# Local layers: the order of v, weighing and the up products, the path of the recurrent projections, two norms' banks and the bias offsets

## The chip, the cores and the metric

The kernel runs on one core of a Trainium2 chip. The metric is the device time of one execution in microseconds (us). The core's engines are TensorE (PE, matrix products into the PSUM banks), ScalarE (ACT, functions by table), VectorE (DVE), GpSimd (POOL) and SyncE (SP, which issues the DMAs). Each works through its own instructions in the order written; between engines semaphores are raised by `then_inc` and waited for by `wait_ge`.

## The reference, cut to what matters

The whole computation is in fp32, with D = 128 features. Here it stands with the kernel's shapes, B = 4 sequences of T = 512 tokens:

```python
x = x + 0.5 * mix_ffn(layernorm(x))            # not touched
x = x + t5_attention(layernorm(x))             # not touched
x = x + 0.5 * mix_ffn(layernorm(x))            # not touched
x = x + 0.5 * local_layers(layernorm(x))       # first pass
x = x + min_gru(layernorm(x))                  # between the passes
x = x + 0.5 * local_layers(layernorm(x))       # second pass, same weights

def _layer(x, wqkv, qs, ksc, wo, lg, lb, w1, b1, w2, b2):    # local_layers: twice, l = 0, 1
    h = shift_token(x)
    q, k, v = split(h @ wqkv)                  # 8 heads of 64
    q, k = l2norm(q) * qs, l2norm(k) * ksc
    q, k = rotary_xpos(q, k)
    o = local_attention(q, k, v)               # windows of 64, each sees itself and the one before
    x = x + o @ wo
    h = layernorm(shift_token(x)) * lg + lb
    a, g = split(h @ w1 + b1)                  # 341 each, padded to 384
    return x + (a * gelu(g)) @ w2 + b2

def min_gru(x, Wz, bz, Wh, bh, gamma, beta):   # a scan in logarithms over T; plainly written:
    z = sigmoid(x @ Wz + bz)
    g = where(x @ Wh + bh >= 0, x @ Wh + bh + 0.5, sigmoid(x @ Wh + bh))
    h[t] = (1 - z[t]) * h[t-1] + z[t] * g[t]
    return layernorm(h) * gamma + beta + x
```

The kernel takes the gain `lg` into the norm's scaling. The shift `lb` it multiplies by w1 once and adds to the bias: `b1 + lb @ w1`. This sum is the "offset" that the change touches.

## The kernel before, in words

Up to 449 us run the parts that are not touched. What remains is the local stage (class `LocalLayers`), written as one software pipeline of 66 slots. Two passes of two layers over 4 sequences of 4 tiles of 128 tokens give 64 tiles; tile n has its scores masked and exponentiated in slot n (slot n + 1 from tile 32 on). In a slot PE works for five tiles at once:

- `project_qk` (L1322, L1323) for two tiles ahead, into the banks LA_QK, and `project_v` (L1332), into bank LA_V;
- `turn` (L1396): transposes the weights of attention of the last tile into the banks LA_PT;
- `project_out` (L1424) for the tile before it;
- `turn_qk` (L1354): transposes q and k of the next tile into LA_PT, which ACT copies out (`copy_qk`, L1654); then ACT copies v out (`copy_v`, L1636);
- `weigh` (L1417): weights times v for the last tile; `score` (L1384): scores of the next tile into LA_S.

Each four tiles (a group: one sequence in one layer) are followed by a feed-forward block in three slots: the norm (L1438, L1442), the "up" slot and the "down" slot (L1460). In an up slot PE makes three gate products and three value products (`up`, L1454; 384 hidden features in three blocks). ACT loads another function table (L1748), takes three gelus of the gate products (`gelu`, L1694) and loads the first table again (L1756). A value product goes to the bank of its own gate product and so waits for that gelu. DVE then multiplies (`gate`, L1878). The three banks are the two of the scores and LA_V: so the third gate product waits for `copy_v`, and `score` waits for the first two gatings. Up slots are 7, 11, 15, 19, 23, 27, 31, 35, 40, 44, 48, 52, 56, 60 and 64.

The recurrence (`SlotGru`) of sequence b lies in slots 25 + 4b to 29 + 4b (the last two a slot later for b = 3): the norm before; two projections (`project`, L1015) into LA_PT, where ACT copies the first (`copy_gate`, L1025) and DVE splits the second in a positive and a negative part (`split`, L1030, L1031) and adds up x (L1033), at the end of the slot; the gates; the scan and the centring of the norm of the state ("middle"); and of the norm after it ("after"). The two norms (`SlotNorm`: centre L964, vary L968, square L972, logarithm L976, exponential L978, scale L983 or L985) use LA_PT too, so `turn` and `turn_qk` wait for them (`wait_gru_read`).

`offsets` (L927) makes `lb @ w1` in slot 5 with 12 products of one column each; DVE adds the bias (L945).

## Time and profile before

| | |
|---|---|
| runs | 1178.09, 1178.32, 1181.03 us; median 1178.32 |
| profiled execution | 1175.85 us, its span 1174.1 us |
| PE busy | 1128.7 us, 96% |
| DVE, ACT busy | 913.1 us and 919.7 us, 78% each |
| POOL busy | 618.5 us, 53% |
| mean granted clock of PE | 0.999 |

The span runs from the first to the last instruction of the profiled execution. An fp32 product shows as two records (passes) in the trace, so "x2" is one product of 512 columns. A product's end is modelled: its 1.02 us or so overlap with the next, and the time it takes from its neighbours is the distance between two starts. In a timeline row the bracket at the end is the engine's idle time before the group and what ended it.

### The profile page before, as it was taken

How to read it: one execution, taken by the hardware profiler on the slowest of the kernel's cores; microseconds unless marked ns; L12 is line 12 of the kernel's file. 1: busy time of each engine (PE TensorE's matmuls, PEld its weight loads, DVE VectorE, ACT ScalarE, POOL GpSimd, SP SyncE). 2: the span in 40 equal slices, each digit the busy share in tenths (PEclk: the TensorE clock that was granted, in tenths of full speed). 3: DMA queues.
4: the chain of work that ended last, by engine and by line, in shares of the span. 5: the costliest groups of instructions: out<-in, count | busy, mean ns of one | idle time of the engine just before them, and what ended most of it. 6: DMA issues, size and time to landing. Idle time of an engine off the chain costs nothing.

```text
span 1174.1 us, 39847 instructions
## 1 busy us (share of the span) xinstructions
PE 1128.7 (96%) x15754; PEld 688.9 (59%) x15754; DVE 913.1 (78%) x2423; ACT 919.7 (78%) x2451; POOL 618.5 (53%) x406
## 2 busy tenths in 40 slices
PE   8899999999999998999999999988999899999997
PEld 3355655655565553676666666555556566666664
DVE  4798988998999878887777777767887777777763
ACT  5877877777778777887788787876778877878874
POOL 4466666665656545664555455333454454645540
PEclk9999999999999999999999999999999999999999
DMA  7411111111111123111121011011010111111110
GB/s 269 172 39 40 57 40 57 40 57 40 50 46 50 46 85 91 53 34 42 24 47 42 20 41 33 19 33 37 15 41 20 42 33 29 42 42 29 33 42 19
DMA packets 30361, 58.31 MB, mean 50 GB/s; under 512 B 5680, under 2 KB 7152, under 8 KB 30176
## 3 DMA queue, kind: packets, MB, share of 16 engines
q1 hardware_dynamic: 30176, 55.77, 17.5%
q8 instruction: 125, 2.05, 0.8%
q14 instruction: 60, 0.49, 0.1%
HBM read 15.32 MB, written 1.11 MB: 14 GB/s over the span
## 4 chain that ended last, share of the span: by engine, by line
PE 83%; ACT 7%; issue 4%; DVE 3%; DMA 2%; POOL 1%; SPq 1%; ACTq 0%; POOLq 0%; DVEq 0%
PE ps L312 11%; PE ps L289 10%; PE ps L1454 6%; PE ps L1417 5%; PE ps L1384 5%; PE ps L1354 5%; PE ps L1322 4%; PE ps L1332 4%; PE ps L1424 4%; PE ps L1396 4%; PE ps L1323 3%; PE ps L1460 3%; PE ps L322 3%; ACT arena L1662 2%; PE ps L273 2%
## 5 line engine op out<-in xcount | busy, mean ns | idle before, releaser
L241 POOL TENSOR_TENSOR arena<-arena 128x1024 f32<-128x1024 f32 x128 | 241.1, 1893 | 148.8 <-DVE arena L520 148.7
L416 ACT ACTIVATE arena<-arena 128x512 f32<-128x512 f32 x256 | 182.4, 714 | 78.1 <-DVE arena L506 77.7
L1264 POOL TENSOR_TENSOR arena<-arena 128x1024 f32<-128x1024 f32 x64 | 121.4, 1897 | 230.4 <-DVE arena L1840 230.4
L1662 ACT ACTIVATE arena<-arena 128x128 f32<-128x128 f32 x512 | 198.3, 390 | 30.4 <-DVE arena L1832 29.9
L506 DVE CUSTOM_DVE_ANT_0 arena<-ps,arena 128x512 f32<-128x512 f32 x256 | 164.2, 688 | 26.9 <-PE ps L289 24.5
L1832 DVE CUSTOM_DVE_ANT_0 arena<-ps,near,arena 128x128 f32<-128x128 f32 x512 | 144.4, 346 | 33.8 <-PE ps L1384 33.7
L516 DVE STREAM_TRANSPOSE arena<-arena 128x1024 f32<-128x1024 f32 x128 | 157.8, 1234 | 1.1 <-POOL arena L241 0.9
L312 PEld LDWEIGHTS ps<-arena 32*64 32x64 f32 x8192 | 119.4, 130 | 55.2 <-issue 52.3
L1271 POOL TENSOR_TENSOR arena<-arena 128x1024 f32<-128x1024 f32 x64 | 151.0, 2360 | 0.1
L312 PE MATMUL ps<-arena 32*64 32x128 f32 x8192 | 136.4, 274 | 5.0 <-issue 3.9
L289 PE MATMUL ps<-arena 64*128 64x512 f32 x512 | 137.5, 629 | 2.0 <-DVE arena L506 1.4
L1662 ACT ACTIVATION_READ_ACCUMULATOR arena<-arena 128x1 f32 x512 | 96.9, 189 | 0.0
L1417 PEld LDWEIGHTS ps<-arena 128*64 128x64 f32 x2048 | 64.9, 138 | 44.4 <-issue 44.4
L1277 POOL TENSOR_TENSOR arena<-arena 128x512 f32<-128x512 f32 x64 | 67.7, 1058 | 43.5 <-ACT arena L1645 36.8
L1454 PE MATMUL ps<-arena 128*128 128x512 f32 x180 | 84.0, 602 | 0.8 <-DVE arena L1832 0.6
L1815 DVE TENSOR_TENSOR arena<-ps,arena 128x1024 f32<-128x1024 f32 x64 | 77.7, 1215 | 4.4 <-POOL arena L1271 2.2
L1396 PEld LDWEIGHTS ps<-consts,arena 128*128 128x128 f32 x512 | 59.6, 140 | 35.7 <-issue 35.6
L1805 DVE TENSOR_REDUCE arena<-arena 128x16 f32<-128x1024 f32 x64 | 77.4, 1209 | 0.0
L1636 ACT ACTIVATE arena<-ps 128x512 f32<-128x512 f32 x64 | 37.7, 588 | 49.4 <-PE ps L1332 49.4
L1824 DVE TENSOR_TENSOR arena<-ps,arena 128x1024 f32<-128x1024 f32 x64 | 75.2, 1175 | 1.4 <-ACT arena L1629 1.4
L1384 PEld LDWEIGHTS ps<-arena 64*64 64x64 f32 x2048 | 55.6, 133 | 33.2 <-issue 29.6
L1354 PE MATMUL ps<-consts,arena 128*128 128x128 f32 x512 | 68.0, 276 | 7.2 <-POOL arena L1277 4.2
(161 smaller groups left out, 2150.0 us busy)
## 6 DMA issues: line engine op xcount, KB each, us to landing
arena<-arena SPq DMA_DIRECT2D x127, 128.0 KB, 2.4
arena<-arena SPq DMA_DIRECT2D x64, 192.0 KB, 2.6
arena<-rel_rows SPq DMA_DIRECT2D x16, 448.0 KB, 9.2
arena<-arena SPq DMA_DIRECT2D x64, 64.0 KB, 2.1
arena<-y SPq DMA_DIRECT2D x30, 128.0 KB, 2.3
arena<-arena SPq DMA_DIRECT2D x15, 127.8 KB, 2.4
arena<-in_wqkv SPq DMA_DIRECT2D x2, 768.0 KB, 5.0
x<-in_x SPq DMA_DIRECT2D x4, 256.0 KB, 4.7
```

The source lines that it names most:

```text
L241: nc.gpsimd.tensor_tensor(e, e, scale, ALU.mult).then_inc(self.normed, 1)
L289: nc.tensor.matmul(ps[:, T5_S + i, :], self.q[rows, u % 2, qt * P:(qt + 1) * P], self.kk[rows, u % 2, :], start=True, stop=True).then_inc( ...
L312: last = nc.tensor.matmul(ps[cols, T5_W + a, 0:P], self.v[rows, u % 3, (a - c) % self.GROUPS, c // self.GROUPS, cols], self.pt[rows, u % 2 ...
L416: nc.scalar.activation(self.e[:, r % 3, i, :], self.neg[:, i, :], ACT.Exp, bias=self.nmax[:, i:i + 1], scale=-1.0, accum_out=self.sums[:, ...
L506: nc.vector.tensor_tensor_reduce(out=self.neg[:, i, :], in0=ps[:, T5_S + i, :], in1=self.bias_all[:, 2 * (u % PAIRS) + h, at:at + T], scal ...
L516: nc.vector.transpose(self.pt[:, u % 2 * 2:u % 2 * 2 + 2, qt, :], self.e[:, r % 3, 2 * s:2 * s + 2, :]).then_inc(self.turned, 1)
L1271: nc.gpsimd.tensor_tensor(flat(self.rot), flat(self.cosp), flat(self.sinp), ALU.add).then_inc(self.rotated, 1)
L1354: last = nc.tensor.transpose(ps[:, LA_PT + j // 4, j % 4 * P:(j % 4 + 1) * P], pair, k.ident)
L1417: last = nc.tensor.matmul(O[j * DK:(j + 1) * DK, hp * P + half * WIN:hp * P + (half + 1) * WIN], self.v[:, 2 * i + half, h * DK:(h + 1) * ...
L1454: nc.tensor.matmul(ps[:, self.UP[c], :], w.w1[:, g // B % DEPTH, a, c * P:(c + 1) * P], self.hn, start=True, stop=True).then_inc(self.gate ...
L1662: nc.scalar.activation(self.e[:, s, h, :], self.neg[:, h, :], ACT.Exp, bias=self.nmax[:, h:h + 1], scale=-1.0, accum_out=self.sums[:, s, h ...
L1832: nc.vector.tensor_tensor_reduce(out=self.neg[:, h, :], in0=ps[:, LA_S + h % 2, h // 2 * P:(h // 2 + 1) * P], in1=k.near[:, min(n % NT, 1) ...
```

## The change

1. In an up slot PE's `project_v` for the tile two ahead stands before `turn_qk`, where a tile ahead exists. The order "three gates, `weigh`, three values" becomes "three gates, two values, `weigh`, last value". ACT's order there is the same.
2. ACT copies both projections of the recurrence out of PSUM (`copy_projected`); DVE splits the copy on SBUF, one slot later, behind the rotation of that slot.
3. The norms of the recurrence get other banks: the centred values of "middle" and "after" in LA_PT + 1 and the variances in LA_PT; "after" of the first sequence uses the q/k banks. `turn` and `turn_qk` wait for the first bank's reader ahead of their first half and for the second's ahead of their second half. For the first sequence DVE scales after all masks.
4. The offsets are made as rows: 4 products of 384 columns, a copy by DVE, and in the next slot three transposes; DVE then adds the bias.

PE, an up slot (the second), before; `project_v` is L1332, `turn_qk` L1354, the up products L1454, `weigh` L1417, `score` L1384:

```order
L1424 MATMUL ps<-arena 128x128 x4
L1354 MATMUL ps<-consts,arena 128x128 x8
L1332 MATMUL ps<-arena 128x512
L1454 MATMUL ps<-arena 128x512 x3
L1417 MATMUL ps<-arena 64x64 x16
L1454 MATMUL ps<-arena 128x512 x3
L1384 MATMUL ps<-arena 64x128 x16
```

The same place after; the lines are in the same order of names L1449, L1356, L1379, L1485, L1442, L1409:

```order
L1449 MATMUL ps<-arena 128x128 x4
L1356 MATMUL ps<-arena 128x512
L1379 MATMUL ps<-consts,arena 128x128 x8
L1485 MATMUL ps<-arena 128x512 x5
L1442 MATMUL ps<-arena 64x64 x16
L1485 MATMUL ps<-arena 128x512
L1409 MATMUL ps<-arena 64x128 x16
```

(`project_out`, `project_v`, `turn_qk`, up products, `weigh`, up product, `score`.) `project_v` moved up by one, and two value products moved ahead of `weigh`.

DVE, from the end of the first sequence's projection slot on, before; L1030, L1031 and L1033 are the split and the sum, the rows behind them the masks:

```order
L1863 SCALAR_TENSOR_TENSOR arena<-ps,vec,arena 128x512
L1805 TENSOR_REDUCE arena<-arena 128x16
L1030 TENSOR_SCALAR arena<-ps,vec 128x512
L1031 TENSOR_SCALAR arena<-ps,vec 128x512
L1033 SCALAR_TENSOR_TENSOR x<-x,vec,y 128x512
L1832 ISA arena<-ps,near,arena 128x128
```

After, in the slot behind it, from the last mask on; L1050, L1052 and L1054 are now the split and the sum:

```order
L1874 ISA arena<-ps,near,arena 128x128
L1888 COPY arena<-ps 128x512
L1857 TENSOR_TENSOR arena<-ps,arena 128x1024
L1050 TENSOR_SCALAR arena<-arena,vec 128x512
L1052 TENSOR_SCALAR arena<-arena,vec 128x512
L1054 SCALAR_TENSOR_TENSOR x<-x,vec,y 128x512
L1900 TENSOR_TENSOR arena<-ps,y 128x128
L1882 RECIPROCAL arena<-arena 128x8
```

The three operations moved behind the eight masks, the copy of the turned block (L1888) and the first rotation (L1857), and the splits read SBUF instead of PSUM.

```diff
--- before.py
+++ after.py
@@ -922,11 +923,17 @@
...
         for l in range(DEPTH):
-            for j in range(2 * HB):
-                at = P + 2 * HB * l + j
-                last = nc.tensor.matmul(k.ps[:, LA_O, at:at + 1], self.w1[:, l, j // HB, j % HB * P:(j % HB + 1) * P],
-                                        k.vcol(C_LNB + l), start=True, stop=True)
+            for a in range(2):
+                at = P // 4 * (2 * l + a)
+                last = nc.tensor.matmul(k.ps[at:at + 1, LA_O, P:P + HIDP], k.vcol(C_LNB + l), self.w1[:, l, a, :], start=True, stop=True)
         last.then_inc(self.offset_made, 1)
+
+    def turn_offsets(self, pe):
+        k, nc = self.k, self.k.nc
+        pe.wait_ge(self.offset_copied, 1)
+        for j in range(HB):
+            last = nc.tensor.transpose(k.ps[:, LA_O, (j + 1) * P:(j + 2) * P], self.offset_rows[:, j * P:(j + 1) * P], k.ident)
+        last.then_inc(self.offset_turned, 1)
 
...
@@ -938,20 +945,26 @@
...
 
+    def copy_offsets(self, dve):
+        k, nc = self.k, self.k.nc
+        dve.wait_ge(self.offset_made, 1)
+        nc.vector.tensor_copy(self.offset_rows, k.ps[:, LA_O, P:P + HIDP]).then_inc(self.offset_copied, 1)
+
     def add_offsets(self, dve):
         k, nc = self.k, self.k.nc
-        dve.wait_ge(self.offset_made, 1)
+        dve.wait_ge(self.offset_turned, 1)
         n = 2 * HB * DEPTH
-        nc.vector.tensor_tensor(self.b1.rearrange("p l c -> p (l c)"), k.ps[:, LA_O, P:P + n], k.vec[:, C_B1:C_B1 + n],
-                                ALU.add).then_inc(self.b1_made, 1)
+        turned = k.ps[:, LA_O, P:P + HIDP].rearrange("p (j q c) -> p q j c", j=HB, q=2 * DEPTH)[:, :, :, 0]
+        nc.vector.tensor_tensor(self.b1.rearrange("p l (a j) -> p (l a) j", a=2), turned,
+                                k.vec[:, C_B1:C_B1 + n].rearrange("p (q j) -> p q j", j=HB), ALU.add).then_inc(self.b1_made, 1)
 
...
 
-    def __init__(self, k, name, bank, sq, rstd, src, dst, gate, gain=None, eps=LN_EPS, last_bank=None):
+    def __init__(self, k, name, bank, spare, sq, rstd, src, dst, gate, gain=None, eps=LN_EPS, first=None, last=None):
         self.k, self.sq, self.rstd, self.src, self.dst, self.gate, self.gain = k, sq, rstd, src, dst, gate, gain
-        self.banks = (bank,) * (B - 1) + (bank if last_bank is None else last_bank,)
+        self.banks = ((bank, spare) if first is None else first,) + ((bank, spare),) * (B - 2) + ((bank, spare) if last is None else last,)
         self.eps = eps
...
@@ -959,30 +972,33 @@
...
+    def is_logged(self, b):
+        return self.logged, b + 1
...
     def centre(self, pe, b):
...
-        self.k.nc.tensor.matmul(self.k.ps[:, self.banks[b], :], self.k.centre, self.src(b), start=True, stop=True).then_inc(self.centred, 1)
+        self.k.nc.tensor.matmul(self.k.ps[:, self.banks[b][0], :], self.k.centre, self.src(b), start=True, stop=True).then_inc(self.centred, 1)
...
-        self.k.nc.tensor.matmul(self.k.ps[:, self.banks[b] + 1, :], self.k.average, self.sq, start=True, stop=True).then_inc(self.varied, 1)
+        self.k.nc.tensor.matmul(self.k.ps[:, self.banks[b][1], :], self.k.average, self.sq, start=True, stop=True).then_inc(self.varied, 1)
...
@@ -1000,10 +1016,10 @@
...
         x, y = (lambda b: k.x[:, b, :]), (lambda b: k.y[:, b, 1:PADT])
-        self.before = SlotNorm(k, "gru_before", LA_S, sq, rstd, x, y, gate)
-        self.middle = SlotNorm(k, "gru_middle", LA_PT, own_sq, own_rstd, lambda b: self.state, lambda b: self.normed,
+        self.before = SlotNorm(k, "gru_before", LA_S, LA_S + 1, sq, rstd, x, y, gate)
+        self.middle = SlotNorm(k, "gru_middle", LA_PT + 1, LA_PT, own_sq, own_rstd, lambda b: self.state, lambda b: self.normed,
                                lambda b: (self.scanned, b + 1), gain=k.vcol(C_GAMMA), eps=4 * LN_EPS)
-        self.after = SlotNorm(k, "gru_after", LA_PT, own_sq, own_rstd, x, y, lambda b: (self.done, b + 1), last_bank=LA_S)
+        self.after = SlotNorm(k, "gru_after", LA_PT + 1, LA_PT, own_sq, own_rstd, x, y, lambda b: (self.done, b + 1), first=(LA_QK, LA_QK + 1), last=(LA_S, LA_S + 1))
 
...
@@ -1014,28 +1030,33 @@
...
 
-    def wait_projected_read(self, pe, b):
-        pe.wait_ge(self.copied, b + 1)
-        pe.wait_ge(self.split_made, 2 * b + 2)
-
-    def copy_gate(self, act, b):
-        act.wait_ge(self.projected, 2 * b + 1)
+    def wait_projected_read(self, pe, b, second):
+        if second:
+            pe.wait_ge(self.copied, 2 * b + 2)
+        else:
+            pe.wait_ge(self.copied, 2 * b + 1)
+
+    def copy_projected(self, act, b):
         if b >= 1:
             act.wait_ge(self.opened, 3 * b)
-        self.k.nc.scalar.activation(self.z, self.k.ps[:, LA_PT, :], ACT.Copy).then_inc(self.copied, 1)
+            act.wait_ge(self.steps, 2 * b)
+        for j, to in enumerate((self.z, self.low)):
+            act.wait_ge(self.projected, 2 * b + j + 1)
+            self.k.nc.scalar.activation(to, self.k.ps[:, LA_PT + j, :], ACT.Copy).then_inc(self.copied, 1)
 
...
         k, nc = self.k, self.k.nc
-        dve.wait_ge(self.projected, 2 * b + 2)
-        nc.vector.tensor_scalar(self.pos, k.ps[:, LA_PT + 1, :], k.vcol(C_BHP), 0.5, ALU.add, ALU.max).then_inc(self.split_made, 1)
-        nc.vector.tensor_scalar(self.low, k.ps[:, LA_PT + 1, :], k.vcol(C_BH), 0.0, ALU.add, ALU.min).then_inc(self.split_made, 1)
+        dve.wait_ge(self.copied, 2 * b + 2)
+        nc.vector.tensor_scalar(self.pos, self.low, k.vcol(C_BHP), 0.5, ALU.add, ALU.max).then_inc(self.split_made, 1)
+        dve.wait_ge(self.split_made, 2 * b + 1)
+        nc.vector.tensor_scalar(self.low, self.low, k.vcol(C_BH), 0.0, ALU.add, ALU.min).then_inc(self.split_made, 1)
         dve.wait_ge(*self.before.is_ready(b))
...
         k, nc = self.k, self.k.nc
-        act.wait_ge(self.copied, b + 1)
+        act.wait_ge(self.copied, 2 * b + 2)
         act.wait_ge(self.split_made, 2 * b + 2)
...
@@ -1106,6 +1127,7 @@
+        weights.offset_rows = self.hidden[:, 0, 0:HIDP]
@@ -1318,6 +1340,8 @@
...
+            if self.gru_in(self.slot_of(n) - 4, 5) == 0:
+                pe.wait_ge(*self.gru.after.is_ready(0))
...
@@ -1331,25 +1355,26 @@
...
 
-        def wait_gru_read(slot):
+        def wait_gru_read(slot, second):
             b = self.gru_in(slot, 2)
             if b is not None:
-                self.gru.wait_projected_read(pe, b)
+                self.gru.wait_projected_read(pe, b, second)
             b = self.gru_in(slot, 4)
             if b is not None:
-                pe.wait_ge(*self.gru.middle.is_ready(b))
+                pe.wait_ge(*(self.gru.middle.is_ready(b) if second else self.gru.middle.is_logged(b)))
             b = self.gru_in(slot, 5)
-            if b is not None and b < B - 1:
-                pe.wait_ge(*self.gru.after.is_ready(b))
+            if b is not None and 0 < b < B - 1:
+                pe.wait_ge(*(self.gru.after.is_ready(b) if second else self.gru.after.is_logged(b)))
 
...
                 pe.wait_ge(self.pt_first, self.last_to(self.slot_of(n) - 2) + 1)
-            wait_gru_read(self.slot_of(n) - 2)
+            wait_gru_read(self.slot_of(n) - 2, False)
             for j in range(self.HEADS // 2):
...
                     pe.wait_ge(self.pt_second, self.last_to(self.slot_of(n) - 2) + 1)
+                    wait_gru_read(self.slot_of(n) - 2, True)
                 pair = self.rot[:, 2 * j:2 * j + 2, :].rearrange("p a d -> p (a d)")
...
@@ -1388,8 +1413,8 @@
...
-            wait_gru_read(self.slot_of(n))
...
+                wait_gru_read(self.slot_of(n), g == 1)
...
@@ -1431,6 +1456,12 @@
...
+
+        def wait_projected_read(slot):
+            made = self.last_to(slot + 2) + 1
+            pe.wait_ge(self.squared, made)
+            pe.wait_ge(self.cos_made, made)
+            pe.wait_ge(self.sin_made, made)
...
@@ -1496,10 +1527,15 @@
...
                 w.offsets(pe)
+            if early == NT:
+                w.turn_offsets(pe)
             if norm is not None:
...
                 self.gru.before.vary(pe, first)
+            early_v = ahead is not None and not ends and downs is None and (ups is not None)
+            if early_v:
+                project_v(ahead)
             if after is not None:
...
@@ -1507,20 +1543,23 @@
...
                 down(downs)
-            elif ahead is not None and not ends:
+            elif ahead is not None and not ends and not early_v:
                 project_v(ahead)
...
             if ups is not None:
-                for c in range(HB):
-                    up(ups, slot, c, 1)
-            if last is not None:
+                up(ups, slot, 0, 1)
+                up(ups, slot, 1, 1)
+                up(ups, slot, 2, 1)
+                up(ups, slot, 0, 0)
+                up(ups, slot, 1, 0)
                 weigh(last)
-            if downs is not None and ahead is not None:
-                project_v(ahead)
-            if ups is not None:
-                for c in range(HB):
-                    up(ups, slot, c, 0)
+                up(ups, slot, 2, 0)
+            else:
+                if last is not None:
+                    weigh(last)
+                if downs is not None and ahead is not None:
+                    project_v(ahead)
             if project is not None:
...
@@ -1528,7 +1567,10 @@
...
-                wait_turned_read(slot)
+                if final:
+                    wait_turned_read(slot)
+                else:
+                    wait_projected_read(slot)
...
@@ -1755,7 +1797,7 @@
...
-                self.gru.copy_gate(act, project)
+                self.gru.copy_projected(act, project)
...
@@ -1912,23 +1954,30 @@
...
             middle_ends, final_ends = self.gru_in(slot - 1, 4), self.gru_in(slot - 1, 5)
+            split = self.gru_in(slot - 1, 2)
             if n is not None:
...
                 self.gru.middle.scale(dve, middle_ends)
-            if final_ends is not None and final_ends < B - 1:
+            if final_ends is not None and 0 < final_ends < B - 1:
                 self.gru.after.scale(dve, final_ends)
...
                     mask(n, h)
+            if final_ends == 0:
+                self.gru.after.scale(dve, final_ends)
             if middle_ends is not None:
...
                 rotate_cos(ahead)
+            if split is not None:
+                self.gru.split(dve, split)
             if early == NT - 1:
+                w.copy_offsets(dve)
+            if early == NT:
                 w.add_offsets(dve)
...
@@ -1958,8 +2007,6 @@
...
-            if project is not None:
-                self.gru.split(dve, project)
...
```

## Rows read from the trace of the kernel before

**Rows 1.** The page's busy times; the local stage as one stretch (us, busy by engine, clock).
```profile
PE 1128.7 (96%) x15754; PEld 688.9 (59%) x15754; DVE 913.1 (78%) x2423; ACT 919.7 (78%) x2451; POOL 618.5 (53%) x406
...
449.00:1174.00 725.00, 691.91 (x6490) 440.37 (x6490) 531.99 (x1557) 573.32 (x1665) 353.52 (x258) 1.00 0.16 36
```

**Rows 2.** Timeline of PE, an up slot: start, duration, engine, line, operation.
```profile
565.64 1.06 PE L1354 MATMUL ps<-consts,arena 128*128 128x128 f32 x8
566.54 1.02 PE L1332 MATMUL ps<-arena 128*128 128x512 f32 x2
567.40 2.74 PE L1454 MATMUL ps<-arena 128*128 128x512 f32 x6
570.07 1.15 PE L1417 MATMUL ps<-arena 128*64 128x64 f32 x32
571.15 2.84 PE L1454 MATMUL ps<-arena 128*128 128x512 f32 x6
574.08 1.10 PE L1384 MATMUL ps<-arena 64*64 64x128 f32 x32
```

**Rows 3.** ACT and DVE in that slot; all gelus (ns, least, median, most).
```profile
566.93 1.01 ACT L1654 ACTIVATE arena<-ps 128x1024 f32<-128x1024 f32 x1
...
568.44 1.28 ACT L1748 ACT_TABLE_LOAD   x1
569.74 1.84 ACT L1694 ACTIVATE arena<-ps,arena 128x512 f32<-128x512 f32 x3
...
572.32 2.47 DVE L1878 SCALAR_TENSOR_TENSOR arena<-ps,arena 128x512 f32<-128x512 f32 x3 [2.83 <-PE ps L1454]
...
L1694 ACT ACTIVATE arena<-ps,arena x45: 678/687/689, 528.5 to 1147.4; 128x512 f32<-128x512 f32 x45
```

**Rows 4.** Timelines of PE and ACT, two places with waits, slots 31 and 32.
```profile
785.73 1.12 PE L1454 MATMUL ps<-arena 128*128 128x512 f32 x2 [0.23 <-ACT arena L1636]
786.78 1.15 PE L1417 MATMUL ps<-arena 128*64 128x64 f32 x32
...
794.42 1.06 PE L1354 MATMUL ps<-consts,arena 128*128 128x128 f32 x8 [0.23 <-ACT arena L1669]
...
795.52 1.02 ACT L1654 ACTIVATE arena<-ps 128x1024 f32<-128x1024 f32 x1 [1.25 <-PE ps L1354]
```

**Rows 5.** Timelines, the first sequence's projection slot and the next.
```profile
728.18 1.10 PE L1384 MATMUL ps<-arena 64*64 64x128 f32 x32
...
733.80 1.06 PE L1354 MATMUL ps<-consts,arena 128*128 128x128 f32 x8 [0.83 <-issue]
...
728.29 0.75 DVE L1030 TENSOR_SCALAR arena<-ps,vec 128x512 f32<-128x512 f32 x1 [1.31 <-PE ps L1015]
...
730.27 0.34 DVE L1832 CUSTOM_DVE_ANT_0 arena<-ps,near,arena 128x128 f32<-128x128 f32 x1
...
730.66 0.40 ACT L1662 ACTIVATE arena<-arena 128x128 f32<-128x128 f32 x1 [1.80 <-DVE arena L1832]
```

**Rows 6.** PE's norm product in slot 39; a split-like operation on SBUF.
```profile
879.21 1.10 PE L1438 MATMUL ps<-arena,consts 128*128 128x512 f32 x2 [1.20 <-DVE arena L1832]
...
1161.39 0.41 DVE L1977 TENSOR_SCALAR arena<-arena,vec 128x384 f32<-128x384 f32 x1
```

**Rows 7.** PE and ACT around the first sequence's final norm, slots 29 and 30.
```profile
764.40 1.12 PE L964 MATMUL ps<-x,consts 128*128 128x512 f32 x2 [0.51 <-ACT arena L1654]
...
769.89 1.06 PE L1396 MATMUL ps<-consts,arena 128*128 128x128 f32 x8 [2.28 <-DVE y L983]
...
771.99 0.60 ACT L1679 ACTIVATE arena<-ps 128x512 f32<-128x512 f32 x1 [0.71 <-PE ps L1438]
```

**Rows 8.** PE, the offsets in slot 5.
```profile
504.66 2.74 PE L927 MATMUL ps<-vec,arena 128*128 128x1 f32 x24
```

**Rows 9.** PE near the end: a wait for a DMA; the four us behind it.
```profile
1133.18 1.12 PE L1438 MATMUL ps<-arena,consts 128*128 128x512 f32 x2 [1.88 <-DMA arena<-arena]
...
1134.00:1138.00 4.00, 4.00 (x16) 2.72 (x15) 0.49 (x2) 2.67 (x10) 1.22 (x1) 0.57 0.05 14
```

More of the change, by code:

```diff
@@ L905, in __init__ @@
         self.tabled, self.offset_made, self.b1_made = (k.sem(f"local_{n}") for n in ("tabled", "offset_made", "b1_made"))
+        self.offset_copied, self.offset_turned = k.sem("local_offset_copied"), k.sem("local_offset_turned")
     def load(self, sp, l):
@@ L982, in scale @@
         if self.gain is None:
-            self.k.nc.vector.tensor_tensor(self.dst(b), self.k.ps[:, self.banks[b], :], self.rstd, ALU.mult).then_inc(self.ready, 1)
+            self.k.nc.vector.tensor_tensor(self.dst(b), self.k.ps[:, self.banks[b][0], :], self.rstd, ALU.mult).then_inc(self.ready, 1)
         else:
-            self.k.nc.vector.scalar_tensor_tensor(out=self.dst(b), in0=self.k.ps[:, self.banks[b], :], scalar=self.gain, in1=self.rstd,
+            self.k.nc.vector.scalar_tensor_tensor(out=self.dst(b), in0=self.k.ps[:, self.banks[b][0], :], scalar=self.gain, in1=self.rstd,
                                                   op0=ALU.mult, op1=ALU.mult).then_inc(self.ready, 1)
```

4 lines of the change are left out of this document (2 added, 2 removed).

## The prediction

> **What bounds the kernel now.** I read the page first: TensorE (PE) is busy for 96% of the span, VectorE (DVE) and ScalarE (ACT) for 78% each, and the granted clock is at its upper level (2.4 GHz) nearly throughout [rows 1]. The change touches only the local stage, so next I read the busy time by stretch: from 449 us to the end PE works 691.91 of 725.00 us [rows 1]. All waits of PE there come to 33 us, so a new order on PE can cost as easily as gain. Then the list of waits: PE's longest single one is 2.28 us, for a norm of the recurrence [rows 7]. Last the timeline of one slot with feed-forward "up" products, engine by engine.
>
> In such a slot (the one at 565 us; there are 15, as 45 gelus in threes [rows 3] say, and the ten that lie clear of the recurrence repeat it) PE goes without a gap: `turn_qk` at 565.64, `project_v` 566.54, three gate products 567.40, `weigh` 570.07, three value products 571.15, the next `score` at 574.08, so 8.44 us from `turn_qk` to `score` [rows 2]. The three value products take 2.93 us where the three gate products take 2.67: their last 0.2 to 0.3 is `score` waiting for DVE to free its banks (its gating, L1878, from 572.32) [rows 2, 3]. On ACT a chain runs beside it: copy of q and k (L1654) 566.93, behind it the copy of v, table load 568.44, gelus from 569.74, the first finished at 569.74 + 0.69 = 570.43 [rows 3]. The first value product needs that gelu. It has 0.7 us in hand, and only because `weigh` stands between.
>
> **Part 1: v first, and weighing among the value products.** Two things move on PE in an up slot. `project_v` comes ahead of `turn_qk`, though ACT still copies q and k before v; and `weigh` no longer stands between the gate and the value products but ahead of the last value product.
>
> Step by step from the plain slot. `project_v` occupies 567.40 - 566.54 = 0.86, so `turn_qk` starts 0.86 later, 566.50, and ends 1.06 later, 567.56. ACT starts a copy 0.04 after such an end (794.42 + 1.06 = 795.48, copy at 795.52 [rows 4]), thus at 567.60 and not 566.93: 0.67 late. All behind it on ACT is in order and has no slack, so the first gelu ends at 570.43 + 0.67 = 571.10. With as much again (0.05) for PE to see the result, the first value product starts at 571.15. That is where it starts today; but now `weigh` has not been done. PE stands still from about 570.07 to 571.15.
>
> From 571.15: first product after a wait 1.05 (785.73 to 786.78 [rows 4]), second 0.86, `weigh` 1.08 (570.07 to 571.15 [rows 2]), third 0.86 to 0.96: 3.85 to 3.95, against 2.93 today. The wait for DVE is gone in that, since the first two banks are freed during `weigh`. So 0.92 to 1.02 a slot; I take 0.97. The third gate product needs the copy of v, which now ends by 568.44 and then by 569.11, when it is due at 569.12: no cost. This holds for 12 slots: the ten, the one behind the recurrence's last projection, and the last of all, which has no `project_v` but whose first gelu also ends only where `weigh` now ends. 12 x 0.97 = **+11.6 us**. Bounds: no gap at all leaves 12 x -0.26 = -3.1; 12 x 1.1 = 13.2 if restarting after the wait costs a little more.
>
> The three other up slots lie in the recurrence. In two of them `turn_qk` already stands 0.83 and 0.94 us for ACT today (the first in rows 5); `project_v` now fills that hole, `turn_qk` starts where it did, and 8.55 us follow (566.50 to 575.05) in place of 8.44: +0.1 and 0.0. The third has no `turn_qk`; its ACT chain gains what part 2 gives and PE ends about as before: -0.2 with the next slot's wait. Sum -0.1.
>
> **Part 2: projections copied by ACT, split by DVE a slot later.** Four slots, one for each sequence. Today DVE's two splits and a sum (728.29 to 730.27) stand ahead of the masks, though `score` ended at 729.28; masks, exponentials and ACT's copy of the turned block all come about 0.9 late, and `turn_qk` waits 0.83 [rows 5]. Afterwards the masks start at once; ACT carries one more copy of 0.6 (it has 1.80 idle just there [rows 5]), so its exponentials gain 0.75 to 0.95. In three sequences this gain is already spent above (the holes that `project_v` fills). In the fourth the masks hold back the feed-forward norm's first product for 1.20 us [rows 6]; the `score` behind it comes up to 1.3 earlier, if the split, now behind the rotation, doesn't make DVE late with that norm's scaling, for which `score` waits. With the splits at 0.75 each as from PSUM [rows 5] I count DVE 0.5 late there and the gain is 0.8; by the nearest row of such an operation on SBUF, 0.41 for 384 columns [rows 6], the two are some 0.5 shorter and the gain 1.3. I take **-1.3**; cover gone altogether: 0.
>
> That 0.41 is where a rule helps: the Trainium skill, "VectorE: DVE Perf Modes", section "Mode 2×_2P", says that an operation with a single tensor operand in SBUF can use both read ports and give two fp32 results a cycle, and one from PSUM cannot. By it the later split is cheaper, by the 1x rate it is not; the trace agrees with the rule (0.41 for 384 columns from SBUF, 0.75 for 512 from PSUM).
>
> **Part 3: norms in other banks.** The first sequence's final norm goes to the q/k banks, which are free there. Today its centring waits for the copy of q and k, 0.51 and a restart [rows 7]: -0.6. And `turn` waits 2.28 for the norm's scaling on DVE [rows 7]; that goes, but the next thing is late: the exponentials on ACT wait for the same inversion. What comes earlier is only ACT's square of the feed-forward norm, which waits 0.71 for PE today [rows 7], and with it the chain to the next projection, 0.8 with the restart. Together **-1.45** (bounds -0.6 and -2.9). The split waits of the other norms (first half on the logarithm, second on the result) release waits that end no idle time today: 0.
>
> **Part 4: offset rows.** 24 thin passes fill some 2.6 us [rows 8]. Four products of 384 columns take 384/512 of 0.86 each: 2.6. Three transposes come on top at 0.11 (8 in 0.90 [rows 2]): +0.33. DVE's copy of 384 columns is hidden by `turn_qk` and `project_v`. **+0.3** (0 to 0.9).
>
> **Sum.** 11.6 - 0.1 - 1.3 - 1.45 + 0.3 = +9.1 us. The profiled execution took 1175.85 us (span 1174.1); 1184.9 follows for it. The median of the runs shown is 2.5 us above, 1178.32, and the forecast for the median is **1187.4 us**.
>
> **The rivals.** *A, no change:* ACT starts its chain as today, because the modelled end of `turn_qk` is later than its true one, or the exponentials ahead of the copy slip into the gap; then a slot costs only 570.43 + 0.05 + 3.90 - 574.08 = 0.30, 12 x 0.30 = 3.6, and with -2.6 of the rest the kernel ends 1.1 us later: 1179.4. For it: today the copy starts when the exponentials end, not when `turn_qk` does. Against: there is a copy that starts 0.04 after the turn when ACT has nothing else [rows 4]. 7%.
>
> *B, faster:* the first gelu is in time altogether. The point from which it decides is a gelu ending by 570.0, a full 1.1 us before what I work out. Then the wait of `score` for DVE goes in 15 slots (-0.26 each, -3.9), the 0.83 and 0.94 holes close (-1.8), parts 2 to 4 give -2.5: -8.2, 1170.1. For it: the new order does give DVE its time. Against: a table load of 1.28 us on ACT which nothing shortens [rows 3]. 8%.
>
> *C, the clock:* after a wait of 1.88 us for a DMA the granted clock is 0.57 over the 4 us from 1134 [rows 9], mostly its lower level (1.2 GHz): 4 x 0.43 = 1.7 us lost. The new gaps of 1.1 us in 14 slots could do this: 14 x 1.7 = 24 more, 1211. Against: the 2.28 us wait is followed by a transposing group at its usual 1.06 [rows 7]. The Trainium skill, "TensorE: Matmul & The Clock Gate", section "What's actually happening", lets idle time halve the clock; by it shorter gaps in a busy stretch should do nothing. The trace shows one wait with a fall and a longer one without. 4%.
>
> **How the numbers follow.** The forecast has 81%, with a range of its own of 1182 to 1191. A has 7, B 8, C 4. The range that should hold eight of ten is 1181.0 to 1192.0: the low end has the slot at 0.6 and part 3 at its best, the high end the slot at 1.1, part 2 without gain, and 2 us by which medians of three differ (1178.09 to 1181.03 here). What this measurement can tell from no change is about 0.3%, 3.5 us. Faster 0.08 (B); same 0.08 (A and the lowest edge of the forecast); slower 0.84.
>
> **What would show it.** In a plain up slot of the new profile: a wait of PE of about 1.1 us ahead of the first value product, ended by a gelu, 13 or 14 times; `turn_qk` to ACT's copy with nothing between; no wait of ACT's copy on anything but the turn; DVE's gates done before `score`. In part 2 no splits ahead of masks and no 1.20 wait; in part 3 `turn` without the 2.28. Wrong if value products start within 0.3 us of the last gate product, or if the stretch from the end of `project_out` to `score` in such a slot stays at 8.4 us and does not grow to 9.4.

## The result and the profile after

The changed kernel took 1185.36 us (median of 11 runs, 1180.12 to 1189.67), the kernel before 1178.90 (11 runs, 1174.06 to 1184.77). The ratio is 1.0051, with a 95% interval of 1.0031 to 1.0070: 6.0 us slower (3.7 to 8.3). The forecast of 1187.4 us was 2.0 above what was measured, its difference of 9.1 us 3.1 above.

The profiled execution took 1187.26 us with a span of 1185.5. First the busy times on its page (engine, us, share, instructions), to be read against [rows 1], and the page's row for the up products:

```profile
PE 1133.5 (96%) x15741; PEld 685.0 (58%) x15741; DVE 911.1 (77%) x2424; ACT 923.8 (78%) x2455; POOL 616.8 (52%) x406
...
L1485 PE MATMUL ps<-arena 128*128 128x512 f32 x180 | 89.8, 618 | 13.3 <-ACT arena L1736 12.7
```

The busy shares hardly moved. The second row holds the change: PE now stands still for 13.3 us ahead of up products, 12.7 of them for a gelu (L1736). The list of PE's waits from 440 to 1190 us (us in total, times, longest) says in its first row how often:

```profile
PE ps L1485 <- ACT arena L1736: 12.7, 15, 0.9
```

Once in each of the 15 up slots, 0.88 in the plain ones and 0.46 in slot 31. The timelines of PE and ACT in the slot of [rows 2, 3] (start, duration, engine, line, operation, idle time before and who ended it):

```profile
567.06 1.02 PE L1356 MATMUL ps<-arena 128*128 128x512 f32 x2
567.92 1.04 PE L1379 MATMUL ps<-consts,arena 128*128 128x128 f32 x8
568.80 2.89 PE L1485 MATMUL ps<-arena 128*128 128x512 f32 x6
572.56 1.98 PE L1485 MATMUL ps<-arena 128*128 128x512 f32 x4 [0.88 <-ACT arena L1736]
574.48 1.15 PE L1442 MATMUL ps<-arena 128*64 128x64 f32 x32
575.56 1.13 PE L1485 MATMUL ps<-arena 128*128 128x512 f32 x2
576.62 1.10 PE L1409 MATMUL ps<-arena 64*64 64x128 f32 x32
...
569.00 1.02 ACT L1696 ACTIVATE arena<-ps 128x1024 f32<-128x1024 f32 x1 [0.41 <-PE ps L1379]
569.92 0.59 ACT L1678 ACTIVATE arena<-ps 128x512 f32<-128x512 f32 x1
570.53 1.28 ACT L1790 ACT_TABLE_LOAD   x1
571.82 1.84 ACT L1736 ACTIVATE arena<-ps,arena 128x512 f32<-128x512 f32 x3
```

Read it from ACT. Its copy of q and k (L1696) used to follow the exponentials without a pause; now it waits 0.41 us for `turn_qk` (L1379), which stands behind `project_v` (L1356) on PE and ends at 568.96. Everything behind it on ACT is in order, so the first gelu ends at 571.82 + 0.69 = 572.51, and PE starts the value product at 572.56. By the profile the gates ended 0.88 before. `weigh` (L1442), which used to fill that time, now stands behind two value products.

**Where the time went, slot by slot.** I measured each slot of the local stage from the start of one `score` to the start of the next, in the profiled execution of each kernel. In most slots these lengths repeat to 0.01 us between executions wherever the work is the same, so they show the difference much more sharply than the total. Slots 10, 22, 26, 47 and 51 don't: there PE waits for a DMA that lands sooner or later from one execution to the next, and the length varies by 0.4 to 1.4. Nor do 43 and 63, where the clock falls in some executions. (In us; "old order" to "best" are experiments told below.)

```
slot                        before  after  old    weigh  v      gelus  part 1  best
                                           order  only   only   first  alone
5 (offsets)                 10.16   8.89   8.87   8.89   8.91   8.91   10.17   8.88
plain up slot, ten of them  13.18  14.17  13.18  13.64  13.18  12.88   14.17  12.88
26 (waits for a DMA)        12.21  12.06  12.43  12.28  12.36  12.43   12.47  12.10
27 (up, in the recurrence)  14.05  14.17  13.13  13.63  13.18  12.88   14.55  12.88
28 (down, behind it)        11.30  11.32  11.31  11.32  11.74  11.54   11.32  11.54
29                          11.92  11.36  11.36  11.36  11.36  11.37   11.92  11.37
30 (its norm)               12.69  11.87  11.87  11.88  11.87  11.86   12.69  11.86
31 and 32 (up)              22.85  22.77  22.06  22.77  22.06  22.79   23.68  22.05
35 (up, in the recurrence)  14.16  14.17  13.14  13.64  13.18  12.88   14.66  12.88
39 (fourth split)           10.75   9.53   9.54   9.53   9.54   9.53   10.75   9.53
43 (norm of the recurrence) 10.77  12.43  10.77  10.77  10.77  12.46   10.77  10.77
44 (up)                     13.43  14.18  13.33  13.77  13.18  12.88   14.17  12.88
```

(The plain slots are 7, 11, 15, 19, 23, 40, 48, 52, 56 and 60; slot 40 has 13.33 with the old order and 13.78 with weigh only.) The last up slot, 64, has no `score` behind it; from the last `score` to the first down product it takes 13.01 in place of 11.85.

After minus before: part 1 is 10 x 0.99 + 0.75 + 1.16 = +11.8 us in twelve slots and +0.1 in the other three; part 2 is -1.2 in slot 39; part 3 is -0.56 - 0.82 = -1.4; part 4 is -1.27 in slot 5 and +0.25 in slot 6. Sum +8.2. The 0.15 by which slot 26 is shorter is not in it: PE's wait for a DMA there is 0.58 us in place of 0.72, and "gelus first" and "best", which do the same work in that slot, differ by more (12.43 and 12.10). The spans of the two profiled executions differ by 11.4. What is left is not of the change's making as far as these traces show: 1.7 us are gone before the local stage starts (first `score` at 463.44, against 461.75), and 1.66 in slot 43, where TensorE's clock fell; the slots with an uneven DMA give 0.9 back, slot 63 adds 0.3, and 0.4 is hundredths of many slots and the end. Two windows (us, busy by engine, granted clock, DMA share, GB/s) and the PE rows ahead of them, after:

```profile
926.35 1.10 PE L1409 MATMUL ps<-arena 64*64 64x128 f32 x32 [1.08 <-DVE y L999]
928.25 2.08 PE L1346 MATMUL ps<-arena 128*128 128x512 f32 x2 [0.80 <-DVE arena L1913]
...
928.00:930.00 2.00, 1.75 (x2) 0.84 (x3) 1.97 (x14) 1.38 (x7) 0.00 (x0) 0.55 0.75 169
930.00:932.00 2.00, 2.00 (x4) 0.86 (x3) 0.49 (x4) 0.33 (x3) 0.00 (x0) 0.59 0.00 0
```

and the same two waits in the kernel before, with the stretch behind them:

```profile
922.35 1.10 PE L1384 MATMUL ps<-arena 64*64 64x128 f32 x32 [1.08 <-DVE y L983]
924.25 1.13 PE L1322 MATMUL ps<-arena 128*128 128x512 f32 x2 [0.80 <-DVE arena L1871]
...
925.00:927.00 2.00, 2.00 (x6) 0.78 (x5) 1.49 (x12) 2.00 (x9) 0.00 (x0) 1.00 0.29 69
```

The waits are equal to the hundredth, 1.08 and 0.80. Once the clock is mostly at its lower level of 1.2 GHz over the next 4 us (0.55 and 0.59) and `project_qk`'s first product (two passes) takes 2.08 in place of 1.13; once it stays at 2.4 GHz. A difference between two single executions holds such falls on one side or the other, which is why medians and slot lengths are compared from here on.

### The profile page after: what moved, and what is told of

The parts are those of the page before. It is cut to its first block, busy times and chain, and to the rows that moved or that the text cites. A ratio compares the mean times of both kernels' runs of the same rounds, so it can differ in the third digit from the quotient of the medians.

```text
span 1185.5 us, 39841 instructions
## 1 busy us (share of the span) xinstructions
PE 1133.5 (96%) x15741; PEld 685.0 (58%) x15741; DVE 911.1 (77%) x2424; ACT 923.8 (78%) x2455; POOL 616.8 (52%) x406
## 4 chain that ended last, share of the span: by engine, by line
PE 80%; ACT 8%; issue 5%; DVE 2%; POOL 1%; DMA 1%; SPq 1%; ACTq 0%; DVEq 0%; POOLq 0%
PE ps L312 11%; PE ps L289 10%; PE ps L1442 5%; PE ps L1409 5%; PE ps L1346 5%; PE ps L1379 4%; PE ps L1449 4%; PE ps L1356 4%; PE ps L1485 4%; PE ps L1421 4%; PE ps L1347 4%; PE ps L1491 3%; PE ps L322 3%; ACT arena L1704 2%; PE ps L260 2%
## 5 line engine op out<-in xcount | busy, mean ns | idle before, releaser
L1485 PE MATMUL ps<-arena 128*128 128x512 f32 x180 | 89.8, 618 | 13.3 <-ACT arena L1736 12.7
L1442 PEld LDWEIGHTS ps<-arena 128*64 128x64 f32 x2048 | 64.9, 138 | 44.4 <-issue 44.4
L1857 DVE TENSOR_TENSOR arena<-ps,arena 128x1024 f32<-128x1024 f32 x64 | 77.8, 1215 | 3.9 <-POOL arena L1293 2.2
L1920 DVE SCALAR_TENSOR_TENSOR arena<-ps,arena 128x512 f32<-128x512 f32 x45 | 33.8, 751 | 57.6 <-PE ps L1485 56.0
L1346 PE MATMUL ps<-arena 128*128 128x512 f32 x128 | 72.2, 646 | 2.0 <-DVE arena L1857 0.9
```

The lines of the kernel that those rows point to most:

```text
L1346: nc.tensor.matmul(ps[:, LA_QK, :], tokens, w.wqkv[:, l, 0, :], start=True, stop=True)
L1442: last = nc.tensor.matmul(O[j * DK:(j + 1) * DK, hp * P + half * WIN:hp * P + (half + 1) * WIN], self.v[:, 2 * i + half, h * DK:(h + 1) * ...
L1485: nc.tensor.matmul(ps[:, self.UP[c], :], w.w1[:, g // B % DEPTH, a, c * P:(c + 1) * P], self.hn, start=True, stop=True).then_inc(self.gate ...
```

## The experiments

Each ran beside the kernel before on the same chip: the first four where that kernel took 1178.90 us, the other four on another chip where it took 1176.76. My theory: an up slot is longer because two edits spend the same 0.7 us, the lateness of the first gelu that `weigh` used to cover. One edit delays the gelu, the other takes the cover away. The rivals: one of the two costs it all; the other parts do; or it is the clock in the new gaps.

**The change without part 1.** The up slots in the old order, all else as changed.

```diff
-            early_v = ahead is not None and not ends and downs is None and (ups is not None)
+            early_v = False
...
                 up(ups, slot, 2, 1)
+                weigh(last)
                 up(ups, slot, 0, 0)
                 up(ups, slot, 1, 0)
-                weigh(last)
                 up(ups, slot, 2, 0)
```

> The changed kernel with PE's up slots in the order of before (turn_qk, project_v, three gates, weigh, three values); parts 2 to 4 stay. Theory (the first gelu is late, and only the up slots cost): an up slot clear of the recurrence is 13.18 us again, the loss of 0.99 in 12 slots goes, and what is left are the gains of parts 2 to 4 with the two holes in front of turn_qk closed: 6 us faster than before, about 1173, and 14 us faster than the changed kernel by the slots. Rival (the gap is only where another cost shows, for example the clock or the new banks' waits): the time stays within 3 us of the changed kernel.

Measured: 1169.71 us (1167.38 to 1175.07) against 1178.90, ratio 0.9938 (0.9916 to 0.9959), 7.3 us faster than before by the ratio. Plain up slots are back at 13.18. So part 1 carries the whole loss, and parts 2 to 4 are a gain. They gain more than the -2.5 of my sum for two reasons. The offsets gave -1.0 where I had +0.3. And the up slots in the recurrence are shorter now: 27 and 35 fall to 13.13 and 13.14, and 31 with 32 by 0.79, a gain that part 1 had eaten in the changed kernel.

**Part 1 alone, on the kernel before.** The same two moves on PE, nothing else.

> The kernel before with nothing but the new order of PE in up slots (part 1 alone). Theory: 12 up slots clear of the recurrence's first three sequences go from 13.18 to 14.17 (the last one 1.16 more), the holes of 0.83 and 0.94 ahead of turn_qk no longer help, since ACT's exponentials stay late there: 0.4 more in each, and about 1 in slot 31. Sum +14 us, about 1192; with the gains of parts 2 to 4 seen in the run with the old order (7 us) that gives the changed kernel. Rival (parts 2 to 4 carry some of the loss): less than 9 us over before.

Measured: 1190.66 us (1188.48 to 1192.12) against 1176.76, ratio 1.0117 (1.0095 to 1.0140): +13.9 by the medians. PE's list of waits has the same line:

```profile
PE ps L1454 <- ACT arena L1700: 13.1, 15, 0.9
```

By slots it is 11.8 in the twelve, and 1.8 in slots 27, 31 with 32, and 35 (0.50, 0.83, 0.50). With the -7.3 of the run above that makes +6.6 for the two halves of the change; the whole measured +6.0.

**One move at a time.** Weigh among the value products, but `project_v` behind `turn_qk` as it was (`early_v = False` alone):

> The changed kernel with project_v back behind turn_qk in up slots, weigh still ahead of the last value product. Theory: ACT's chain starts as before, the first gelu ends at 570.43 in the times of the slot at 565 us, and the first value product, due at 570.07, waits about 0.4; a slot costs 0.3 to 0.35 over before instead of 0.99: 13.5 us. Whole kernel about 1.5 us faster than before. Rival (weigh alone makes the cost, v's place does nothing): the slots stay at 14.17.

`project_v` first, but `weigh` between gates and values as it was:

> The changed kernel with weigh back between gates and values, project_v still ahead of turn_qk. Theory: ACT's chain is 0.7 late, but the first gelu ends at 571.10, just when weigh ends, so nothing is seen: the slot stays at 13.18 to 13.25 us and the kernel is as fast as with the old order, 6 us faster than before. Rival (v's place alone makes the cost, by delaying ACT): 0.7 more a slot, 13.9 us, and the kernel 2 us slower than before.

Measured: with weigh moved only 1176.54 us, ratio 0.9987 (0.9965 to 1.0010), and with `project_v` first only 1171.11 us, ratio 0.9936 (0.9914 to 0.9958); both keep the gains of parts 2 to 4. Timelines of the plain up slot, PE and ACT; first with weigh moved only:

```profile
564.88 1.06 PE L1379 MATMUL ps<-consts,arena 128*128 128x128 f32 x8
...
569.72 1.98 PE L1485 MATMUL ps<-arena 128*128 128x512 f32 x4 [0.34 <-ACT arena L1736]
571.63 1.15 PE L1442 MATMUL ps<-arena 128*64 128x64 f32 x32
...
566.17 1.01 ACT L1696 ACTIVATE arena<-ps 128x1024 f32<-128x1024 f32 x1
...
568.98 1.84 ACT L1736 ACTIVATE arena<-ps,arena 128x512 f32<-128x512 f32 x3
```

then with `project_v` first only:

```profile
565.91 1.02 PE L1356 MATMUL ps<-arena 128*128 128x512 f32 x2
566.77 1.04 PE L1379 MATMUL ps<-consts,arena 128*128 128x128 f32 x8
...
570.47 1.15 PE L1442 MATMUL ps<-arena 128*64 128x64 f32 x32
571.55 2.84 PE L1485 MATMUL ps<-arena 128*128 128x512 f32 x6
...
567.85 1.02 ACT L1696 ACTIVATE arena<-ps 128x1024 f32<-128x1024 f32 x1 [0.41 <-PE ps L1379]
...
570.67 1.85 ACT L1736 ACTIVATE arena<-ps,arena 128x512 f32<-128x512 f32 x3
```

With `project_v` first the copy waits 0.41, as in the changed kernel, and the gelu is late; but it ends at 570.67 + 0.69 = 571.36 and `weigh` keeps PE busy until 571.55. Cost 0.00 in a plain slot. With `weigh` moved only, ACT is on time and PE still waits 0.34 for the gelu: +0.46, where 0.3 to 0.35 had been expected. Both together +0.99. Neither rival of one culprit holds: the costs don't add (0.00 + 0.46 is not 0.99), since both draw on the same slack. In the kernel before the gelu ended 571.15 - 570.43 = 0.72 ahead of its use [rows 2, 3]. `project_v` first spends 0.67 of that, moving `weigh` spends 1.08; what exceeds 0.72 is 0, 0.36 and 1.03.

What `project_v` first costs is elsewhere: slots 28, 36 and 41, behind the up slots 27, 35 and 40, grow by 0.43. In slot 28 `turn_qk` waits 0.38 for ACT's copy of the turned block there.

**ACT's side of it.** The changed kernel, but in up slots ACT copies q and k behind the three gelus, so that nothing on ACT's way to the gelu waits for `turn_qk`.

```diff
-            if after is not None:
+            if after is not None and ups is None:
                 copy_qk(after)
...
                     gelu(ups, c)
+                if after is not None:
+                    copy_qk(after)
```

> The changed kernel with one thing moved on ACT in up slots: the copy of q and k comes behind the three gelus, ahead of the second table load (v's copy, table load and gelus come right behind the exponentials). Theory: v's copy starts at 567.0 in the times of the slot at 565 us, the first gelu ends near 569.5, before the first value product is due at 570.07; PE has no gap, DVE's gating is done in time, and the slot takes 12.9 to 12.95 us against 13.18 before and 14.17 in the changed kernel. The last up slot has no such copy and keeps its 1.16. Whole kernel 8 us faster than before, about 1171. Rival (the table load stands in the way whatever is moved, or score now waits for q and k): the slot stays above 13.5 and the gap moves to score.

Measured: 1169.92 us (1167.74 to 1173.15), ratio 0.9928 (0.9901 to 0.9955). The plain up slot, PE and ACT:

```profile
567.85 1.02 PE L1356 MATMUL ps<-arena 128*128 128x512 f32 x2
568.71 1.04 PE L1379 MATMUL ps<-consts,arena 128*128 128x128 f32 x8
569.59 4.46 PE L1485 MATMUL ps<-arena 128*128 128x512 f32 x10
573.98 1.15 PE L1442 MATMUL ps<-arena 128*64 128x64 f32 x32
...
576.11 1.10 PE L1409 MATMUL ps<-arena 64*64 64x128 f32 x32
...
569.88 1.28 ACT L1790 ACT_TABLE_LOAD   x1
571.17 1.88 ACT L1736 ACTIVATE arena<-ps,arena 128x512 f32<-128x512 f32 x3
572.95 1.02 ACT L1696 ACTIVATE arena<-ps 128x1024 f32<-128x1024 f32 x1
```

PE's order is the changed kernel's, to the instruction, and it no longer waits: five up products run as one group of 4.46 us. The slot takes 12.88, 1.29 less than with the change and 0.30 less than before. This settles that the loss was the late gelu and not PE's order in itself. It also shows what that order is good for: the wait of `score` for DVE's gating [rows 2, 3] is gone. The price is the same as above, a later copy of the turned block (slots 28, 36, 41: +0.24, +0.23, +0.33).

**Part 4, the offset rows.** All four rows at partition 0 instead of 0, 32, 64 and 96, so three of the four rows of offsets are overwritten and left out; everything else is the same. One execution.

```diff
-                at = P // 4 * (2 * l + a)
+                at = 0
```

> The changed kernel with all four offset rows written to partition 0 in place of partitions 0, 32, 64 and 96, so three of the four rows are left out. The four products took 0.9 us together in the changed kernel where 2.6 was forecast. Theory (products with one output row in four different 32-column strips of the array run side by side): in one strip they take turns, about 0.65 each, the group 2.6 us and slot 5 is 1.7 us longer. Rival (a product with a single weight column is short by itself): the group stays at 0.9 us and slot 5 at 8.9.

Measured: slot 5 takes 10.35 us, against 8.89 with the change and 10.16 before (total 1186.06; one run says nothing at this size). The eight passes (L928), first as the rows of PE's timeline and of the line (ns least, median, most; first and last start) in the changed kernel:

```profile
506.45 0.83 PE L928 MATMUL ps<-arena,vec 128*1 128x384 f32 x8
507.65 1.09 PE L1379 MATMUL ps<-consts,arena 128*128 128x128 f32 x8 [0.38 <-POOL arena L1299]
...
L928 PE MATMUL ps<-arena,vec x8: 483/484/484, 506.4 to 506.8; 128*1 128x384 f32 x8
```

then with one partition:

```profile
505.39 2.74 PE L928 MATMUL ps<-arena,vec 128*1 128x384 f32 x8
508.06 1.09 PE L1379 MATMUL ps<-consts,arena 128*128 128x128 f32 x8
...
L928 PE MATMUL ps<-arena,vec x8: 483/486/486, 505.4 to 507.6; 128*1 128x384 f32 x8
```

One pass takes the same 484 and 486 ns in both. But with the outputs in four places the eight start within 0.4 us of each other, and with one place within 2.2: side by side, and one after another. The group takes 0.83 us in place of 2.74. Of these 1.9 us 0.38 goes to a new wait of `turn_qk` for GpSimd. The Trainium skill, "TensorE: Matmul & The Clock Gate", Part 3, "Packing small matmuls — row/col tiling", says that products in different column tiles run concurrently, and gives 2.38 times for three of them. This pair of runs agrees: 2.74 / 0.83 = 3.3 times for four. One thing the pair leaves open: with one partition the four rows also go to the same addresses, and no run has four places within one column tile, so it is not shown by itself that the place, and not the shared address, makes them take turns.

**Part 3 undone.** The first sequence's final norm back in the LA_PT banks, its scaling ahead of the masks; the split waits stay. One execution.

```diff
-        self.after = SlotNorm(k, "gru_after", LA_PT + 1, LA_PT, own_sq, own_rstd, x, y, lambda b: (self.done, b + 1), first=(LA_QK, LA_QK + 1), last=(LA_S, LA_S + 1))
+        self.after = SlotNorm(k, "gru_after", LA_PT + 1, LA_PT, own_sq, own_rstd, x, y, lambda b: (self.done, b + 1), last=(LA_S, LA_S + 1))
...
-            if final_ends is not None and 0 < final_ends < B - 1:
+            if final_ends is not None and final_ends < B - 1:
```

> The changed kernel with the first sequence's final norm back in the banks of the turned block, and its waits and DVE's scaling between the masks as before; the rest stays. Theory: slots 29 and 30 are 11.92 and 12.69 us again, instead of 11.36 and 11.87, +1.4 in all, and no other slot changes. Rival (the gain there comes from the split or from the divided waits): they stay.

Measured: slot 29 is back at 11.92, as before. Slot 30 takes 14.10, against 11.87 with the change and 12.69 before. PE there, and the windows behind:

```profile
770.82 0.63 PE L1419 MATMUL ps<-consts,arena 128*128 128x128 f32 x4 [0.89 <-ACT arena L992]
772.01 0.66 PE L1419 MATMUL ps<-consts,arena 128*128 128x128 f32 x4 [0.56 <-DVE y L999]
773.18 1.85 PE L1467 MATMUL ps<-arena,consts 128*128 128x512 f32 x2 [0.51 <-DVE arena L1869]
...
774.00:776.00 2.00, 2.00 (x8) 1.48 (x7) 0.00 (x0) 0.93 (x4) 0.00 (x0) 0.50 0.18 42
776.00:778.00 2.00, 2.00 (x11) 1.47 (x11) 0.49 (x2) 1.47 (x8) 0.49 (x1) 0.80 0.00 0
```

The wait of 2.28 [rows 7] is back in two pieces, 0.89 and 0.56, since the halves of `turn` wait apart, with 0.51 more behind them; and then the clock is at its lower level for 2 us. So +0.56 in slot 29 is shown; in slot 30 a loss is shown, but not its size without the fall, which this one execution can't separate. The 0.82 for slot 30 rests on the slot lengths of before and "part 1 alone" (12.69 both) and of after and the five kernels made from it that keep part 3 (11.86 to 11.88); that part 3 and not part 2 or 4 makes it is argued from the wait that is gone.

**The best of it.** The changed kernel with the gelus first, and `weigh` back between gates and values in the two up slots that have no tile ahead or no block to turn (31 and 64).

```diff
+                between = after is None or ahead is None
...
+                if between:
+                    weigh(last)
                 up(ups, slot, 0, 0)
                 up(ups, slot, 1, 0)
-                weigh(last)
+                if not between:
+                    weigh(last)
```

> The run with the gelus ahead of the copy of q and k, and with weigh put back between gates and values in the two up slots that have no such copy behind it to move (slot 31 and the last). Theory: slot 31 gives back 0.7 and the last 1.16, the other up slots stay at 12.88: 1.9 us faster than that run, 10 us faster than before, about 1168.5. Rival (the two slots wait for something else by now): no gain over it.

Measured: 1167.44 us (1162.99 to 1168.58) against 1176.76, ratio 0.9914 (0.9894 to 0.9934): 10.1 us faster than before by the ratio (7.8 to 12.5). Slots 31 and 32 take 22.05 in place of 22.79 with the gelus first alone. It is the fastest of all, though its interval overlaps that of the gelus first.

## Why the prediction was right, and where it missed

The mechanism of part 1, which is most of the sum, held; the term for the offsets had the wrong sign, and some close agreements are luck, as said below.

- **Part 1 (forecast +11.6, 12 slots at 0.97).** Measured +11.8, ten of them at 0.99. The chain is as worked out: from the start of `turn_qk` to the first value product I had 4.65 us, measured 572.56 - 567.92 = 4.64. Behind it I took 3.85 to 3.95 to `score`; it is 4.06, since the last value product, right behind `weigh`, takes 1.06 to `score` where I had 0.86 to 0.96. What made up for it is at the start of the slot: `project_v` follows `project_out` after 0.89 us (it started at 566.17), where `turn_qk` followed it after 1.02 (564.31 to 565.33 with the old order). Two errors of about 0.1 cancelled, which is luck. The wait itself is 0.88 by the profile where I had looked for about 1.1: I counted it between starts, and the profile counts from the modelled end of the gates. It stands in all 15 up slots, where I had 13 or 14.
- **The three up slots in the recurrence (-0.1).** +0.12, -0.08, and +0.01 in slot 35. Right, and the reason fits: with the old order 27 and 35 fall by 0.9 and 1.0 and 31 with 32 by 0.8, a gain of the other parts that part 1 then spends. That it is part 2's is worked out, not tested.
- **Part 2 (-1.3 in the fourth sequence, nothing elsewhere).** -1.22 in slot 39; the wait of 1.20 [rows 6] is gone, and 0.15 us of a wait for DVE's scaling stands behind it. No run undoes part 2 alone; slot 39 stays at 9.53 or 9.54 with part 1, part 3's bank for the first sequence or the offsets' places changed back, and at 10.75 with part 1 alone, so part 2 is what remains, with part 3's other banks and divided waits as the untested rest. The later splits take 0.48 and 0.49 us, near the 0.5 that I took from [rows 6] and not the 0.75 of the splits from PSUM [rows 5]. The Trainium skill, "VectorE: DVE Perf Modes", "Mode 2×_2P", lets an operation with one tensor from SBUF give two results a cycle, and one from PSUM not. The trace agrees: 0.48 us from SBUF, 0.75 from PSUM. DVE's two splits, and PE's row in slot 39:

```profile
739.34 0.48 DVE L1050 TENSOR_SCALAR arena<-arena,vec 128x512 f32<-128x512 f32 x1
739.85 0.49 DVE L1052 TENSOR_SCALAR arena<-arena,vec 128x512 f32<-128x512 f32 x1
...
887.85 1.10 PE L1409 MATMUL ps<-arena 64*64 64x128 f32 x32 [0.15 <-DVE arena L1905]
```

- **Part 3 (-1.45).** -1.38. `turn` starts without its 2.28, and the gain is far less than that because others are late next, as PE's rows of slot 30 show:

```profile
772.52 1.04 PE L1421 MATMUL ps<-consts,arena 128*128 128x128 f32 x8
774.10 1.10 PE L1469 MATMUL ps<-arena,consts 128*128 128x512 f32 x2 [0.55 <-DMA arena<-arena]
...
776.88 1.12 PE L1473 MATMUL ps<-arena,consts 128*128 128x512 f32 x2 [0.79 <-ACT arena L1721]
```

  I had named ACT's square; the 0.55 for a DMA I had not.
- **Part 4 (+0.3) is the step that failed.** It was -1.0: the sign was wrong and the value lay outside its bounds of 0 to 0.9, and the forecast as a whole could bear it only because part 1 is so much larger. "Four products of 384 columns take 384/512 of 0.86 each: 2.6" holds for products that take turns, as the run with one partition shows (2.74). With one column of weights each, and outputs at partitions 0, 32, 64 and 96, they run side by side in 0.83. From its start to that of `turn_qk` the group now takes 1.20 with the new 0.38 wait for GpSimd, where it took 2.60 (504.66 to 507.26); `project_out` ahead of it takes 0.10 more. That is slot 5. The three transposes are slot 6's +0.25.
- **The sum (+9.1).** By slots +8.2, the 0.9 being part 4's 1.3 less 0.4 of small things; by medians +6.0 (3.7 to 8.3). The 2.2 between these two are just within the interval, and no run separates them further: single executions of one kernel lie 10 us apart, and a fall of the clock here or there is worth 1.7.
- **The rivals.** A, no late gelu: refuted by 15 waits of up to 0.9. B, the gelu in time: not in the changed kernel, but "gelus first" makes it true. I had given it 1170.1 us, 8.2 less than before; that kernel ran at 1169.92, 8.5 less by the ratio. That the totals agree is partly chance: B had nothing for the last up slot's 1.16 or for the 0.8 in slots 28, 36 and 41, and it had the offsets 1.3 too high. C, the clock in the gaps: none of the 0.88 waits in up slots is followed by a fall; a plain up slot is 14.17 or 14.18 in all 10 of them. The falls that the changed kernel had stand behind other waits.

## What to carry to other kernels

Before two independent moves are made, ask whether both draw on the same slack: here one spent 0.67 us and the other 1.08 of the same 0.72. The first cost nothing alone, the second 0.46 a slot, both together 0.99. When an in-order engine reaches its critical operation late, look at what stands ahead of it on that engine and needn't: moving one copy behind three gelus turned a loss of 0.99 us a slot into a gain of 0.30. Measure a change in a periodic kernel by the period (here `score` to `score`, steady to 0.01 us where no DMA and no fall of the clock comes in) and not by the total of one execution, which wanders by ten.

## What was unexpected in the hardware

- Four products with one column of weights each, to partitions 0, 32, 64 and 96 of one bank, take 0.83 us together; to one partition 2.74.
- The same two waits, 1.08 and 0.80 us, are followed by a clock of 0.55 in one execution and 1.00 in another; 2.28 us of waiting [rows 7] were followed by a clock of 1.00, and pieces of 0.89, 0.56 and 0.51 by a fall to 0.50. In slot 63 every execution has a wait of 1.88 to 1.94 for a DMA: in eight the clock falls behind it, and the slot takes 10.54 to 10.86; with the old order and with weigh moved only it doesn't, and the slot takes 9.44 and 9.47. The Trainium skill, "TensorE: Matmul & The Clock Gate", "What's actually happening", lets idle time halve the clock: these runs agree in that each fall seen here stands behind waits, and show that the length of a single wait doesn't decide it.
- In the up slots a product group that follows `project_out` starts 0.89 us after it when it is a plain product, and 1.02 when it is a transposing one (`turn_qk`).
